# Sums of squares of two pairs folded into one tile before TensorE sums them

### What does this kernel compute?

```python
NMEM, NSEQ, C, WF, HF = (30, 16, 256, 22, 22)
p2 = wf * hf
tr = jnp.transpose(train_feats, (1, 2, 0, 3, 4)).reshape(nseq, c, nmem * p2)
te = jnp.transpose(test_feat, (1, 2, 0, 3, 4)).reshape(nseq, c, p2)
tr = tr / jnp.sqrt(jnp.einsum('bij,bij->bj', tr, tr))[:, None, :]
te = te / jnp.sqrt(jnp.einsum('bij,bij->bj', te, te))[:, None, :]
sim = jnp.einsum('bij,bik->bjk', te, tr)
...
p = jax.nn.softmax(softmax_temp * sim, axis=3)
pmt_down = jnp.einsum('mnij,mnj->mni', p, labels_down).reshape(nmem, nseq, wf, hf)
...
```

### What does the change do?

Two pairs share one 128 x 484 tile in the matmuls. GpSimd's sum for the even pair goes to `own`, that for the odd pair to `mate`. Three DMAs within SBUF follow: the upper 64 partitions of `own` go to the lower 64 of `halves`, the upper 64 of `mate` to the upper 64 of `halves`, and the lower 64 of `mate` over the upper 64 of `own`. ScalarE copies `halves` to a PSUM bank (`air`), VectorE adds it to `own` (`fold`). `norm` then has three rows in place of six, with weights that send each half of the partitions to its own row of the sum. Squares are made 18 pairs ahead, not 16, and raw features are loaded 22 ahead, not 20, into the same 20 buffers.

```diff
-SUM = 10
+OWN = 5
+MATE = 2
+HALF = 3
...
-SQUARE = 16
+SQUARE = 18
+LOAD = 22
...
+FOLDS = U // 2
+FOLD0 = FIRST // 2
...
+        fold_bank = n_bank[:, 0:PIX]
...
+            def move(q, p, n2=0):
+
+                x = p // 2
+                if p % 2 == 0:
+                    sp.wait_ge(added, q + 1)
+                    sp.dma_start(halves[0:P // 2, x % HALF, :], own[P // 2:P, x % OWN, :]).then_inc(own_out[x % HALF], 16)
+                else:
+                    sp.wait_ge(added, q + 1)
+                    sp.dma_start(halves[P // 2:P, x % HALF, :], mate[P // 2:P, x % MATE, :]).then_inc(mate_out[x % HALF], 16)
+                    sp.wait_ge(own_out[x % HALF], moves(x, n2))
+                    sp.dma_start(own[P // 2:P, x % OWN, :], mate[0:P // 2, x % MATE, :]).then_inc(mate_in[x % HALF], 16)
...
-                    sp.wait_ge(mulled, q + (SPREAD - RK + 1))
+                    sp.wait_ge(mulled, q + max(SPREAD - RK + 1, LOAD - RAW + 1))
...
-                    load(s + RAW, (s + RAW) % NMEM, (n2 * 2 + (s + RAW) // NMEM) % NSEQ)
+                    if s % 2:
+
+                        sp.wait_ge(aired, n2 * (TWO // 2) + ((s + SQUARE - 1) // 2 - HALF - FOLD0 + 1))
+                    load(s + LOAD, (s + LOAD) % NMEM, (n2 * 2 + (s + LOAD) // NMEM) % NSEQ)
+                    move(q + (SQUARE - 1), s + (SQUARE - 1), n2)
...
+            def air(b, x, n2):
+
+                act.wait_ge(own_out[x % HALF], moves(x, n2))
+                act.wait_ge(mate_out[x % HALF], moves(x, n2))
+                if x % FOLDS == 0:
+                    act.wait_ge(root, b * RSQ)
+                else:
+                    act.wait_ge(folded, n2 * (TWO // 2) + (x - FOLD0))
+                act.copy(fold_bank, halves[:, x % HALF, :]).then_inc(aired, 1)
...
                         exps(q, s, par, 1, guarded)
+                        if u < FOLDS:
+                            air(n2 * (TWO // U) + (s // U + 2), (s // U + 2) * FOLDS + u, n2)
                         exps(q, s, par, 2, guarded)
...
+            def fold(x, n2):
+                dve.wait_ge(aired, n2 * (TWO // 2) + (x - FOLD0 + 1))
+                dve.wait_ge(mate_in[x % HALF], moves(x, n2))
+                dve.tensor_tensor(own[:, x % OWN, :], fold_bank, own[:, x % OWN, :], ALU.add).then_inc(folded, 1)
...
                             if t == 0:
                                 take_rest(q + REST, s + REST)
+                            if t == 2 and u < FOLDS:
+                                fold((s // U + 2) * FOLDS + u, n2)
...
-            def norm(b, s, test):
-
-                pe.wait_ge(added, b * U + U)
+            def norm(b, x0, n2, test):
+
+                pe.wait_ge(folded, n2 * (TWO // 2) + (x0 + FOLDS - FOLD0))
                 if test is not None:
                     pe.wait_ge(te_added, test + 1)
-                pe.wait_ge(root, b * RSQ)
-                rows = U if test is None else U + 1
+                rows = FOLDS if test is None else FOLDS + 1
                 for r in range(rows):
                     for g in range(4):
                         at = slice(g * JP, (g + 1) * JP)
                         mm = pe.matmul(n_bank[32 * g:32 * g + 32, 0:JP],
-                                       (first6 if test is None else first7)[:, :] if r == 0 else hots[:, 31 - r:63 - r],
-                                       te_ss[:, at] if r == U else sumsq[:, (s + r) % SUM, at],
+                                       hots[:, 31 - U:63 - U] if r == FOLDS else hots2[:, 30 - 2 * r:62 - 2 * r],
+                                       te_ss[:, at] if r == FOLDS else own[:, (x0 + r) % OWN, at],
                                        start=(r == 0), stop=(r == rows - 1))
                 mm.then_inc(normed, 1)
```

More of the change, by code:

```diff
@@ L107, in build @@
         sq = [sq_all[:, s] for s in range(2)]
-        sumsq = sb("sumsq", [P, SUM, PIX])
+        own = sb("own", [P, OWN, PIX])
+        mate = sb("mate", [P, MATE, PIX])
+        halves = sb("halves", [P, HALF, PIX])
         rkb = [sb(f"rkb{s}", [P, PIX]) for s in range(RK)]
@@ L123, in build @@
         te_lo = sb("te_lo", [P, 2 * CC * PIX], F32R)
-        first6 = sb("first6", [P, 32])
-        first7 = sb("first7", [P, 32])
         hots = sb("hots", [P, 64])
+        hots2 = sb("hots2", [P, 64])
         root_r = sb("root_r", [P, JP])
@@ L197, in build @@
             sem(k) for k in ("paired", "summed_up", "lined", "evened", "mixed", "inverted", "certified", "blended"))
+        own_out, mate_out, mate_in = ([sem(f"{k}{s}") for s in range(HALF)] for k in ("own_out", "mate_out", "mate_in"))
+        aired, folded = sem("aired"), sem("folded")
         laid, first_scaled, carried = sem("laid"), sem("first_scaled"), sem("carried")
@@ L216, in slots, with moves @@
                 yield s, s // NMEM, s % NMEM // U, s % U
+        def moves(x, n2=0):
+            return n2 * (TWO // 2 // HALF * 16) + (x // HALF - FOLD0 // HALF + 1) * 16
         def either(eng, sequences):
@@ L313, in _ @@
             keep_roots(1, 1, U)
+            sp.wait_ge(mulled, LOAD - RAW)
+            for q in range(RAW, LOAD):
+                load(q, q, 0)
+            for q in range(FIRST, SQUARE - 1):
+                move(q, q)
             with sp.Fori(0, NSEQ // 2) as n2:
@@ L365, in _ @@
             for s in range(RAW):
-                sp.wait_ge(tr_in[s], (PAIRS // RAW + 1) * 16)
+                sp.wait_ge(tr_in[s], (PAIRS // RAW + (2 if s < LOAD - RAW else 1)) * 16)
+            last = (PAIRS + SQUARE) // 2 - 1
+            for f in range(last - 2, last + 1):
+                sp.wait_ge(own_out[f % HALF], moves(f))
+            for f in range(last - 3, last):
+                sp.wait_ge(mate_out[f % HALF], moves(f))
+                sp.wait_ge(mate_in[f % HALF], moves(f))
             for q in range(PAIRS, PAIRS + SPREAD):
@@ L483, in _ @@
         def _(pool):
-            pool.memset(first7[:, :], 1.0).then_inc(inited, 1)
-            pool.memset(first6[:, :], 1.0).then_inc(inited, 1)
             pool.memset(hots[:, :], 0.0).then_inc(inited, 1)
+            pool.memset(hots2[:, :], 0.0).then_inc(inited, 1)
             pool.memset(one[:, :, :], 0.0).then_inc(inited, 1)
@@ L490, in _ @@
             pool.memset(ones[:, :], 1.0).then_inc(inited, 1)
-            pool.wait_ge(inited, 3)
-            pool.memset(first7[:, 1:7], 0.0).then_inc(inited, 1)
-            pool.memset(first6[:, 1:6], 0.0).then_inc(inited, 1)
+            pool.wait_ge(inited, 2)
             pool.memset(hots[:, 31:32], 1.0).then_inc(inited, 1)
@@ L497, in _, with add @@
             pool.memset(num[:, 1, :], 1.0).then_inc(inited, 1)
-            def add(q, s, bodies=0):
-                pool.wait_ge(squared, q + 1)
-                if s >= SUM:
-                    pool.wait_ge(normed, bodies + ((s - SUM) // U + 1))
-                pool.tensor_tensor(sumsq[:, s % SUM, :], sq[s % 2][:, 0, :], sq[s % 2][:, 1, :], ALU.add).then_inc(added, 1)
+            pool.wait_ge(inited, 10)
+            pool.memset(hots2[0:P // 2, 30:31], 1.0).then_inc(inited, 1)
+            pool.wait_ge(inited, 11)
+            pool.memset(hots2[P // 2:P, 31:32], 1.0).then_inc(inited, 1)
+            def add(q, s, n2=0):
+                pool.wait_ge(squared, q + 1)
+                x = s // 2
+                if s % 2 == 0:
+                    if x >= FOLD0 + OWN:
+                        pool.wait_ge(normed, n2 * (TWO // U) + ((x - OWN) // FOLDS + 1))
+                    to = own[:, x % OWN, :]
+                else:
+                    if x >= FOLD0 + MATE:
+                        pool.wait_ge(mate_out[(x - MATE) % HALF], moves(x - MATE, n2))
+                        pool.wait_ge(mate_in[(x - MATE) % HALF], moves(x - MATE, n2))
+                    to = mate[:, x % MATE, :]
+                pool.tensor_tensor(to, sq[s % 2][:, 0, :], sq[s % 2][:, 1, :], ALU.add).then_inc(added, 1)
             def scale(q, s, loads):
@@ L564, in finish @@
                 pool.tensor_tensor(blend[:, :], certain[:, :], xin[:, :], ALU.add).then_inc(blended, 1)
-            pool.wait_ge(inited, 13)
+            pool.wait_ge(inited, 12)
             pool.sem_inc(paired, 1)
@@ L585, in _ @@
                     pool.wait_ge(rest, q + (REST + 1))
-                    add(q + SQUARE, s + SQUARE, n2 * (TWO // U))
+                    add(q + SQUARE, s + SQUARE, n2)
                     scale(q + SCALE, s + SCALE, n2 * (TWO // RK) + ((s + SCALE) // RK + 1))
@@ L732, in _ @@
                 inverse_root(1, step)
-            dve.wait_ge(inited, 13)
+            dve.wait_ge(inited, 12)
             def sequences(guarded):
@@ L781, in norm, with row @@
                         mm = pe.matmul(n_bank[32 * g:32 * g + 32, 0:JP],
-                                       (first6 if test is None else first7)[:, :] if r == 0 else hots[:, 31 - r:63 - r],
-                                       te_ss[:, at] if r == U else sumsq[:, (s + r) % SUM, at],
```

(15 more changed lines are left out.)

### What does the profiler show before the change?

One profiled execution on the slowest core, in us unless ns is written; L12 is line 12 of the kernel. 1 busy time (PEld: TensorE's weight loads), 2 busy tenths in 40 slices (PEclk: granted clock), 3 DMA queues, 4 the chain that ended last, 5 costly groups with the idle time before them and its releaser, 6 DMA issues.

```text
span 2729.9 us, 60409 instructions
## 1 busy us (share of the span) xinstructions
PE 2680.4 (98%) x16002; PEld 2208.8 (81%) x16002; DVE 2125.8 (78%) x5415; ACT 2115.8 (78%) x4906; POOL 1873.6 (69%) x1236
## 2 busy tenths in 40 slices
PE   7999999999999999999999999999999999999996
PEld 5888888888888888888888888888888888888885
DVE  6877777778777787777877877787777877777775
ACT  6777877777777787777877777777777777777775
POOL 4776767767666676766767667676766766667675
PEclk9999999999999999999999999999999999999998
DMA  8667666666766766676676666666667666676764
GB/s 286 189 182 193 188 191 192 187 197 192 191 193 182 203 188 190 177 195 196 190 192 184 186 185 183 192 190 192 191 177 208 193 190 191 177 209 186 194 175 129
DMA packets 246172, 520.47 MB, mean 191 GB/s; under 512 B 40872, under 2 KB 175888, under 8 KB 245753
## 3 DMA queue, kind: packets, MB, share of 16 engines
q1 hardware_dynamic: 244889, 512.83, 67.4%
q10 hardware_dynamic: 864, 2.97, 0.3%
HBM read 512.18 MB, written 3.52 MB: 189 GB/s over the span
## 4 chain that ended last, share of the span: by engine, by line
PE 97%; issue 1%; DMA 1%; DVE 0%; POOL 0%; ACT 0%; SPq 0%; POOLq 0%; DVEq 0%; ACTq 0%
PE banks L810 93%; PE banks L781 4%; DMA raw_all<-L_conv_train_feats 0%; DMA te_rkb<-rkd 0%; DMA rkd<-rk_rows 0%; PE banks L825 0%; SPq L233 0%; POOL tsc_all L510 0%; DVE lo_all L646 0%; POOL prods L527 0%; POOL terms L541 0%; DVE banks L719 0%; DVE banks L635 0%; DVE banks L721 0%; PE banks L791 0%
## 5 line engine op out<-in xcount | busy, mean ns | idle before, releaser
L670 DVE CUSTOM_DVE_ANT_0 banks<-banks,labb 121x484 f32<-121x484 f32 x1920 | 1270.8, 668 | 553.2 <-ACT banks L400 546.3
L400 ACT ACTIVATE banks<-banks 121x484 f32<-121x484 f32 x1920 | 1078.5, 562 | 571.0 <-PE banks L810 555.0
L810 PE MATMUL banks<-hi_all,te_hi 128*121 128x484 f32 x3840 | 1164.4, 384 | 6.1 <-ACT hi_all L447 5.3
L810 PE MATMUL banks<-lo_all,te_hi 128*121 128x484 f32 x3840 | 1156.2, 382 | 4.2 <-issue 4.2
L810 PE MATMUL banks<-hi_all,te_lo 128*121 128x484 f32 x3840 | 1156.4, 382 | 0.0
L504 POOL TENSOR_TENSOR sumsq<-sq_all 128x484 f32<-128x484 f32 x484 | 597.3, 1234 | 805.5 <-DVE lo_all L646 805.1
L510 POOL TENSOR_TENSOR tsc_all<-raw_all,rkb 128x968 f32<-128x968 f32 x483 | 1102.9, 2283 | 27.4 <-DMA rkb<-rkd 27.4
L810 PEld LDWEIGHTS banks<-hi_all,te_hi 128*121 128x121 f32 x3840 | 694.4, 183 | 158.1 <-issue 19.1
L810 PEld LDWEIGHTS banks<-lo_all,te_hi 128*121 128x121 f32 x3840 | 701.2, 183 | 148.5 <-issue 5.6
L810 PEld LDWEIGHTS banks<-hi_all,te_lo 128*121 128x121 f32 x3840 | 701.1, 183 | 142.4
L646 DVE TENSOR_TENSOR lo_all<-tsc_all,hi_all 128x968 fp32r<-128x968 f32 x481 | 623.3, 1296 | 0.0
(11 more groups left out here) (68 smaller groups left out, 457.2 us busy)
## 6 DMA issues: line engine op xcount, KB each, us to landing
raw_all<-L_conv_train_feats SPq DMA_DIRECT2D x494, 484.0 KB, 7.3
rkb<-rkd SPq DMA_DIRECT2D x485, 242.0 KB, 6.8
labb<-labd SPq DMA_DIRECT2D x482, 228.8 KB
te_both<-L_conv_test_feat SPq DMA_DIRECT2D x17, 484.0 KB, 8.9
te_both<-L_conv_train_labels SPq DMA_DIRECT2D x32, 226.9 KB, 3.7
rkd<-rk_rows SPq DMA_DIRECT2D x260, 2.8 KB
te_rkb<-rkd SPq DMA_DIRECT2D x17, 242.0 KB, 5.7
one<-quotd SPq DMA_DIRECT2D x68, 58.6 KB
```

What stands on the lines that cost most here:

```text
L400: act.activation(bank, bank, ACT.Exp, accum_out=column(den, par, s, t)).then_inc(exped, 1)
L670: dve.tensor_tensor_reduce(out=s_bank[(s * JT + t) % BANKS], in0=s_bank[(s * JT + t) % BANKS], in1=labb[s % LAB][:, :], scale=1.0, scalar=0.0,
L810: mm = pe.matmul(s_bank[(s * JT + t) % BANKS], te_part(te, par, c, t), part[:, c, :], start=(k == 0), stop=(k == 5))
```

### How fast was the old version?

| | |
|---|---|
| time, median of 3 runs | 2731.92 us (2730.7 to 2733.91) |
| the profiled execution's own time | 2732.06 us |
| its span in the profile | 2729.9 us |
| TensorE matmul busy | 2680.4 us, 98% |
| VectorE busy | 2125.8 us, 78% |
| ScalarE busy | 2115.8 us, 78% |
| GpSimd busy | 1873.6 us, 69% |
| chain that ended last: scores (L810), sums of squares (L781) | 93%, 4% |
| DMA | 520.47 MB, mean 191 GB/s |

### What happened to the run time?

Run time went up by 4.1%.

The changed kernel took 2841.5 us in the median (2840.07 to 2859.14), the kernel before 2732.91 us beside it: a ratio of 1.0411, with a 95% interval from 1.038 to 1.0443. It is 109 us slower. The forecast was 2780 us, 2740 to 2815: the direction came, the size was more than twice what was forecast (49 us).

The account below looks back on a forecast made before the run. The prediction took TensorE to bound the kernel where the change acts. Waits of 97 us less 51 us saved make 46 us, plus 3 us for VectorE's lag: 2780 us, range 2740 to 2815 us.

Parts of the forecast that it names:

- the wait, body by body: Before the sums of squares, TensorE waits for VectorE's third fold: 1.21 us mean over five bodies, times 80, 97 us.
- the saving: TensorE's sums of squares for pairs are halved: 24 records less, 0.64 us per body, 51 us over 80 bodies.
- the step that put everything else at nothing: ScalarE's copy, VectorE's add and a fifth more DMA bytes find room on the average, DMA being at 69%.
- a lag of VectorE: Folds in the two pairs before let VectorE lag a little more: 3 us in all.
- The other side that the prediction named: VectorE runs further ahead, the fold is ready when sums are due, 51 us come off, to 2681 us; faster 0.14.

### Why was the prediction right in its direction and wrong in its size?

**The main cause of the measured slowdown is a wait by position.** The sums need the third fold of a body, and in VectorE's order that fold stands behind the third weighing of the very pair whose fourth tile TensorE has just finished. TensorE waited 103.6 us for folds, 1.30 us in each of 80 bodies. With the sums moved two tiles later and nothing else but the roots behind them, the wait fell to 8.5 us and the kernel from 2841.5 to 2740.4 us: 101 of the 109 us. With the moves cut to one partition the wait stayed at 109.7 us, so it is neither the DMA traffic nor late data.

**Right: the wait, body by body.** The prediction placed the fold into the trace of before behind the third weighing, with 0.65 us from the one row of the same shape that reads PSUM. For the five bodies of a sequence it gave 2.17, 0.76, 0.87, 1.34 and 0.93 us; the medians measured were 1.98, 0.80, 0.89, 1.31 and 0.87, counted from the end of the scores. The fold took 654 ns. Forecast 97 us in all, measured 103.6; most of the rest is in first bodies of a sequence, up to 5.35 us behind a turn of the loop. The five bodies were no lucky choice: the same sum over all 80 bodies of the trace of before gives 101 us.

**Somewhat off: the saving.** It was put at 51 us, from 26.5 ns a record (40 weight loads in 1.06 us) times 1,920. From the start of the sums to that of the next scores the trace had 116.6 us before and 71.6 us after, a saving of 45.0 us. About half of what is missing comes from sums that run slower behind a long wait, as the last section shows: with the sums later and the moves small, where these waits are gone, the saving up to TensorE's next record was 47.8 us, or 24.9 ns for each of the 1,920.

**Wrong: the step that put everything else at nothing.** The prediction said, by averages of the engines and a DMA share of 69%, that the rest of the added work finds room, and it gave a wait no cost beyond its length. It left out three costs, 48 us together of the 60 that the forecast lacked; the waits were about 7 us longer and the saving about 7 us smaller than forecast, and 3 us had been set aside for a lag of VectorE:

- The start: the first sums came at 69.4 us, before at 51.7 us, 17.7 us later. The pipeline has no lead yet at the start, so ScalarE's first copy waits 5.5 us for a moved half, and the moves and their waits stand in SyncE's queue ahead of the first rows of inverse norms. It is not the bytes: with moves of one partition the first sums still came at 67.7 us. Nor is it the reuse of the mate buffers alone: with a third one they came at 68.6 us. In all three kernels the chain of work that ended last runs through the landing of a first move, which took 7.4 to 7.8 us. That points to the landing rather than to the late rows, but no run took it away, so the cause of the late start stays open.
- The turns of the loop: gaps of TensorE other than ahead of the sums grew from 4.9 to 20.1 us, all of them where the loop of two sequences turns. With the same moves of one partition they were 3.8 us, so it is the moved bytes that lengthen them. The Trainium skill says in "Runtime: NRT & Kernel Launch", section "Instruction fetch mechanics", that a taken branch to a target outside the pages held must wait for a DMA to fetch it. That would fit gaps that grow with DMA traffic, and the trace agrees as far as it marks several of the gaps there "issue", time in which the engine waited for nothing that the profile shows (4.2 us before, 12.8 us after, 3.0 us with the small moves), but no run here shows the fetch itself as the cause.
- Slower scores: between the first and the last sums the scores' matmuls cover 2521.0 us before and 2536.5 us after, 15.5 us more for the same work. This is the lower clock, which came with some of the waits: in its stretches 81 records of scores start 0.41 us apart in the mean where the others start 0.22 us apart, which makes 15.7 us.

With these the account between the first and the last sums closes: 104.5 us of waits (99.0, and 5.5 because the sums of before began 0.07 us ahead of the end of the scores), less 44.4 (the saving of 79 bodies, as the last sums lie behind this stretch), plus 15.2 for other gaps, plus 15.5, is 90.8 us, which is what was measured; 17.7 us of start make it 108.5, against 108.4 between the spans.

**The other side that the prediction named is real in part.** It said that 51 us would come off if the fold were ready when the sums are due. With the sums two tiles later and moves of one partition the kernel took 2711.4 us, 21 us less than before, and 35 us less between the first and the last sums; with full moves it was 0.3% slower than before.

### What carries over to other kernels?

Where one engine is busy for 99.8% of a stretch, the place of a new dependence counts before the work that it saves: lay the producer's end, operation by operation, beside the consumer's start in the timeline of the kernel before. Averages of busy time show no room at the start of a pipeline or at the turn of a loop; new transfers have to be priced there by themselves. And a consumer that nobody awaits soon can often move: two tiles here bought back 101 us.

### What did the runs show of the hardware that was not expected?

A wait of TensorE can cost more than its length. The timeline of after behind the longest wait within the loop, and the windows around it (stretch and its us, then busy us of each engine, granted clock, DMA share, GB/s):

```profile
415.94 1.44 PE L852 MATMUL banks<-own,hots 128*32 128x121 f32 x24 [5.35 <-DVE own L716]
417.31 1.16 PE L881 MATMUL banks<-hi_all,te_hi 128*121 128x484 f32 x2
418.27 1.01 PE L881 MATMUL banks<-hi_all,te_lo 128*121 128x484 f32 x2
...
420.65 0.61 PE L881 MATMUL banks<-hi_all,te_lo 128*121 128x484 f32 x2
```

```profile
405.00:413.70 8.70, 5.59 (x26) 4.31 (x24) 8.09 (x20) 8.70 (x21) 4.70 (x3) 1.00 1.03 267
413.80:420.60 6.80, 4.66 (x32) 3.71 (x33) 2.72 (x8) 0.76 (x4) 3.40 (x2) 0.50 0.91 180
420.70:430.00 9.30, 9.30 (x44) 7.73 (x43) 8.10 (x23) 7.60 (x18) 5.08 (x4) 1.00 0.88 242
```

TensorE stood for 5.35 us; the granted clock fell from 1.00 to 0.50, the lower of its two levels (1.2 of 2.4 GHz), and was back at 420.65. In between a pair of score records came every 0.81 us in place of 0.44, and the same 24 records of the sums spanned 1.44 us in place of 0.83. A wait of 1.97 us ahead of the sums at 587.5 us was followed by the slow pace too:

```profile
587.51 1.17 PE L852 MATMUL banks<-own,hots 128*32 128x121 f32 x24 [1.97 <-DVE own L716]
588.62 1.16 PE L881 MATMUL banks<-hi_all,te_hi 128*121 128x484 f32 x2
589.58 1.01 PE L881 MATMUL banks<-hi_all,te_lo 128*121 128x484 f32 x2
```

Not every wait did this: those of 1.97 us at 240.3 and at 933.1 us kept the full clock. Between the first and the last sums the kernel after had 47 us at the lower clock in twelve stretches, eleven of them at a wait for a fold in the first body of a sequence and one at a turn of the loop. The kernel before had none, and the one with both edits, the later sums and the small moves, had none.
